# Context products with the outermost frame pair on 64 rows, two parities on the two row halves

**Profiler page.** How to read it: one execution, slowest core, us unless ns; L and a number is a source line. 1 busy time by engine, 2 the same in 40 slices (tenths; PEclk the granted TensorE clock), 3 DMA queues, 4 the chain that set the end, 5 groups by cost and what they waited for, 6 DMA issues and landing times.

```text
span 216.2 us, 4299 instructions
## 1 busy us (share of the span) xinstructions
PE 208.2 (96%) x1453; PEld 170.0 (79%) x1453; DVE 132.5 (61%) x468; ACT 122.2 (57%) x208; POOL 4.5 (2%) x27
## 2 busy tenths in 40 slices
PE   7999999989899999999999999999999999999990
PEld 3899999964469879779779689689699599576750
DVE  1454433435364768868868868858958732877642
ACT  2454334336674386495595594594682896386420
POOL 2000000012200000000000000000000000000000
PEclk9999999999999999999999999999999999999999
DMA  6463530000000000000000000000000000023335
GB/s 151 90 155 66 122 64 0 0 0 0 3 3 0 0 3 0 5 0 0 0 0 0 0 0 0 0 0 0 0 0 0 3 2 0 0 77 113 99 112 171
DMA packets 14868, 6.69 MB, mean 31 GB/s; under 512 B 7912, under 2 KB 14792, under 8 KB 14856
## 3 DMA queue, kind: packets, MB, share of 16 engines
q1 hardware_dynamic: 14568, 6.27, 11.1%
q10 hardware_dynamic: 288, 0.27, 0.4%
HBM read 3.48 MB, written 3.06 MB: 30 GB/s over the span
## 4 chain that ended last, share of the span: by engine, by line
PE 95%; DVE 1%; issue 1%; ACT 1%; DVEq 0%; ACTq 0%
PE bank L493 30%; PE bank L363 15%; PE bank L476 8%; PE bank L477 7%; PE bank L478 7%; PE bank L525 5%; PE bank L316 4%; PE bank L573 3%; PE bank L512 3%; PE bank L513 3%; PE bank L439 2%; PE bank L448 2%; PE bank L333 1%; PE bank L338 1%; PE bank L456 1%
## 5 line engine op out<-in xcount | busy, mean ns | idle before, releaser
L493 PE MATMUL bank<-z,e 128*128 128x129 f32 (+1 forms) x576 | 69.3, 276 | 0.0
L493 PEld LDWEIGHTS bank<-z,e 128*128 128x128 f32 (+1 forms) x576 | 67.3, 190 | 0.9
L676 ACT ACTIVATE e<-bank,shift_c 128x746 f32<-128x746 f32 x48 | 42.3, 882 | 25.4 <-PE bank L478 23.9
L477 PE MATMUL bank<-zt_lo,zt_hi 128*128 128x373 f16 x96 | 30.8, 321 | 0.1
L478 PE MATMUL bank<-zt_hi,zt_lo 128*128 128x373 f16 x96 | 30.8, 321 | 0.0
L476 PE MATMUL bank<-zt_hi 128*128 128x373 f16 x94 | 30.4, 324 | 0.2
L722 ACT ACTIVATE g<-bank,fc_bias 128x374 f32<-128x374 f32 x32 | 15.7, 574 | 11.0 <-PE bank L513 11.0
L637 ACT ACTIVATE y<-bank,bias_c 128x373 f32 (+1 forms) x16 | 9.1, 572 | 20.0 <-PE bank L363 20.0
L795 DVE BATCH_NORM_STATS2 bn<-y (+1 forms) x16 | 8.8, 548 | 17.9 <-ACT y L637 17.9
L690 ACT ACTIVATE n<-h,ln_off,ln_rstd 128x128 f32<-128x128 f32 x48 | 19.3, 487 | 0.0
L929 DVE TENSOR_SCALAR z<-h,ln_mean,ln_rstd 128x128 f32<-128x128 f32 x42 | 11.4, 343 | 10.4 <-ACT h L668 10.4
(11 more groups left out here) (137 smaller groups left out, 295.0 us busy)
## 6 DMA issues: line engine op xcount, KB each, us to landing
out<-r SPq DMA_DIRECT2D x8, 256.0 KB
xin<-in_x SPq DMA_DIRECT2D x8, 160.0 KB
out<-r SPq DMA_DIRECT2D x8, 117.0 KB
xin<-in_x SPq DMA_DIRECT2D x8, 74.4 KB
xin<-in_x SPq DMA_DIRECT2D x16, 32.0 KB
fc_rows<-in_L_ffn_fc_w SPq DMA_DIRECT2D x1, 256.0 KB, 3.2
xin<-in_x SPq DMA_DIRECT2D x8, 29.2 KB
wpad<-in_L_tok_W ACTq DMA_DIRECT2D x1, 200.0 KB, 3.3
```

Of the source, the lines that this page charges most:

```text
L477: nc.tensor.matmul(dst, zt_hi[:, at:at + P], zt_lo[:, cols], start=False, stop=False)
L493: last = nc.tensor.matmul(o_ps[:, par, j * (C + 1):(j + 1) * (C + 1)], e[0:rows, k, tile_cols(i):tile_cols(i) + P], z[zu][0:rows, k, :], s ...
L676: nc.scalar.activation(e[:, i, 0:T].rearrange("p (a n) -> p a n", a=2), s_ps[:, i % 2, :, 0:NP], ACT.Exp, bias=shift_c[:, :]).then_inc(e_o ...
```

**Timings so far.**

| what | value |
|---|---|
| time, median of 3 runs | 218.06 us |
| profiled execution's own time | 219.49 us |
| its span | 216.2 us |
| TensorE matmul busy | 208.2 us (96%) |
| VectorE, ScalarE busy | 132.5 us, 122.2 us |
| share of the chain of waits on PE | 95% |
| of that, context products (L363) | 15% |
| DMA over the span | 6.69 MB, 31 GB/s |

**Computes.**

```python
def _L0_tok_ref(x, W, b, gamma, beta):
    CTX = np.array([-2, -1, 0, 1, 2])
    ...
    idx = vi[:, None] + ctx[None, :]
    g = x[:, idx, :]
    g = g.reshape(B, vi.shape[0], -1)
    y = jnp.einsum('blk,ok->blo', g, W) + b
    y = jax.nn.relu(y)
    ...
```

**Change tried.** Two of the six (parity, pair) products need only 64 rows: for the even parity the last pair has weights for 80 features only, and for the odd one the first pair has. 16 features (64 to 79 of the last pair) move to the gathered piece, which grows from 96 to 112 rows and is filled by two further transfers in each load (`X_DMAS` 5 to 7). The even parity's outer pair then uses rows 0 to 63, the odd parity's first pair rows 64 to 127. From the second batch element on, these products are issued alternately for the two parities, between the remaining products of the even and of the odd parity. The first batch element issues them in place, one parity after the other. The gathered weights are copied with one more copy for each parity.

```diff
-XW = P + SPAN * PB
+HALF = P // 2
+PC = D - HALF
+KB = SPAN * PB + PC
+XW = P + KB
...
-X_DMAS = 5
+X_DMAS = 7
...
+                sp.dma_start(xin[u][:, 0:NB - 1, XW - PC:XW],
+                             x_v[b, SPAN - 1:SPAN - 1 + FULL, HALF:D].rearrange("(j p) n -> p j n", p=P))\
+                  .then_inc(x_in[u], 16)
+                sp.dma_start(xin[u][0:ROWS[-1], NB - 1, XW - PC:XW], x_v[b, FULL + SPAN - 1:NPX, HALF:D])\
                   .then_inc(x_in[u], 16)
...
+                turn0 = isinstance(b, int) and b == 0
+                products = ((w_hi, (xa_hi, xb_hi), x_hi_ok), (w_hi, (xa_lo, xb_lo), x_lo_ok), (w_lo, (xa_hi, xb_hi), None))
+
+                def outer_pair(par, k, start, stop):
+                    w, (xa, _), _ = products[k]
+                    rows = slice(0, HALF) if par == 0 else slice(HALF, P)
+                    s = SPAN - 1 if par == 0 else 0
+                    return nc.tensor.matmul(y_ps[:, par, 0:NPE], w[rows, par, s, :], xa[u][rows, s:s + NPE],
+                                            start=start, stop=stop)
 
                 for par in range(2):
-                    if not (isinstance(b, int) and b == 0):
-                        pe.wait_ge(y_ok, 2 * b - 1 + par)
...
+                    if par == 0 and not turn0:
+                        pe.wait_ge(y_ok, 2 * b - 1)
+                    rows = KB if par == 0 else SPAN * PB
+                    for k, (w, (xa, xb), ready) in enumerate(products):
...
-                        for s in range(SPAN + 1):
...
+                        for s in (par, par + 1):
+                            nc.tensor.matmul(y_ps[:, par, 0:NPE], w[:, par, s, :], xa[u][:, s:s + NPE],
+                                             start=(k == 0 and s == par and (par == 0 or turn0)), stop=False)
+                        if turn0:
+                            outer_pair(par, k, False, False)
...
+                        last = nc.tensor.matmul(y_ps[:, par, 0:NPE], w[0:rows, par, SPAN, :], xb[u][0:rows, :],
+                                                start=False, stop=(k == 2 and (par == 1 or turn0)))
...
+                    if par == 0 and not turn0:
+                        pe.wait_ge(y_ok, 2 * b)
+                        for k in range(3):
+                            last = outer_pair(0, k, False, k == 2)
+                            if k == 2:
+                                last.then_inc(y_mm, 1)
+                            outer_pair(1, k, k == 0, False)
+                    else:
+                        last.then_inc(y_mm, 1)
```

More of the change, by code:

```diff
@@ L69, in tower_kernel @@
         wpad = sb("wpad", [P, WPAD])
-        wb = sb("wb", [P, 2, SPAN, PB])
+        wb = sb("wb", [P, 2, KB])
         bias_c = sb("bias_c", [P, 1])
@@ L89, in tower_kernel @@
         xa_lo = [sb(f"xa_lo{u}", [P, NPX + 1], F32R) for u in range(2)]
-        xb_hi = [sb(f"xb_hi{u}", [SPAN * PB, NPE], F32R) for u in range(2)]
-        xb_lo = [sb(f"xb_lo{u}", [SPAN * PB, NPE], F32R) for u in range(2)]
+        xb_hi = [sb(f"xb_hi{u}", [KB, NPE], F32R) for u in range(2)]
+        xb_lo = [sb(f"xb_lo{u}", [KB, NPE], F32R) for u in range(2)]
         y = sb("y", [C, (B - 1) * T + TPAD])
@@ L138, in tower_kernel @@
         fc2t_ps = bank03[:, 0, 0:KC * CH]
-        xa_ps, xb_ps = bank67[:, 0, 0:NPX], bank67[0:SPAN * PB, 1, 0:NP]
+        xa_ps, xb_ps = bank67[:, 0, 0:NPX], bank67[0:KB, 1, 0:NP]
         y_ps = bank45
@@ L231, in load_x @@
                 at = x_v[b, FULL + 1:FULL + 2, P:PF].offset
-                sp.dma_start(xin[u][0:ROWS[-1], NB - 1, PF:XW].rearrange("p (s n) -> p s n", n=PB),
+                sp.dma_start(xin[u][0:ROWS[-1], NB - 1, PF:XW - PC].rearrange("p (s n) -> p s n", n=PB),
                              bass.AP(tensor=x.tensor, offset=at, ap=[[PF, ROWS[-1]], [PF, SPAN - 1], [1, PB]]))\
+                  .then_inc(x_in[u], 16)
+                sp.dma_start(xin[u][:, 0:NB - 1, XW - PC:XW],
+                             x_v[b, SPAN - 1:SPAN - 1 + FULL, HALF:D].rearrange("(j p) n -> p j n", p=P))\
+                  .then_inc(x_in[u], 16)
+                sp.dma_start(xin[u][0:ROWS[-1], NB - 1, XW - PC:XW], x_v[b, FULL + SPAN - 1:NPX, HALF:D])\
                   .then_inc(x_in[u], 16)
@@ L324, in transpose_w @@
                     pe.wait_ge(wb_ok, 1)
-                nc.tensor.transpose(wt_ps[0:SPAN * PB, par, SPAN, :],
-                                    wb[:, par, :, :].rearrange("p s n -> p (s n)"), ident).then_inc(wt_tr, 1)
+                nc.tensor.transpose(wt_ps[0:KB, par, SPAN, :], wb[:, par, :], ident).then_inc(wt_tr, 1)
             def transpose_x(b, u, turn):
@@ L342, in context_products @@
             def context_products(b, u):
-                for par in range(2):
-                    if not (isinstance(b, int) and b == 0):
-                        pe.wait_ge(y_ok, 2 * b - 1 + par)
[L348 to L351, removed]
+                turn0 = isinstance(b, int) and b == 0
@@ L352, in context_products @@
+                for par in range(2):
+                    if par == 0 and not turn0:
+                        pe.wait_ge(y_ok, 2 * b - 1)
+                    rows = KB if par == 0 else SPAN * PB
+                    for k, (w, (xa, xb), ready) in enumerate(products):
+                        first = turn0 and par == 0 and k == 0
                         if par == 0 and ready is not None and not first:
                             pe.wait_ge(ready, b + 1)
-                        if ready is None and isinstance(b, int) and b == 0:
+                        if ready is None and turn0:
@@ L366, in context_products @@
+                        if turn0:
+                            outer_pair(par, k, False, False)
+                        if first:
+                            pe.wait_ge(x_hi_ok, 1)
+                        last = nc.tensor.matmul(y_ps[:, par, 0:NPE], w[0:rows, par, SPAN, :], xb[u][0:rows, :],
+                                                start=False, stop=(k == 2 and (par == 1 or turn0)))
                         if first:
                             transpose_w(1)
-                    last.then_inc(y_mm, 1)
@@ L369, in context_products @@
-                    if par == 0 and isinstance(b, int) and b == 0:
+                    if par == 0 and not turn0:
[7 more added lines that the diff above has]
+                        last.then_inc(y_mm, 1)
@@ L370, in context_products @@
+                    if par == 0 and turn0:
                         transpose_x(1, 1, 0)
@@ L618, in weights_hi @@
                 nc.scalar.activation(w_hi[:, par, 0:SPAN, :], wt_ps[:, par, 0:SPAN, :], ACT.Copy)
-                nc.scalar.activation(w_hi[0:SPAN * PB, par, SPAN, :], wt_ps[0:SPAN * PB, par, SPAN, :], ACT.Copy)\
+                nc.scalar.activation(w_hi[0:KB, par, SPAN, :], wt_ps[0:KB, par, SPAN, :], ACT.Copy)\
                   .then_inc(w_hi_ok, 1)
@@ L777, in _ @@
                 at = D * (1 - par) + P
-                last = nc.vector.tensor_copy(
-                    wb[:, par, :, :], wpad[:, at:at + SPAN * PF].rearrange("p (s n) -> p s n", n=PF)[:, :, 0:PB])
+                nc.vector.tensor_copy(
+                    wb[:, par, 0:SPAN * PB].rearrange("p (s n) -> p s n", n=PB),
+                    wpad[:, at:at + SPAN * PF].rearrange("p (s n) -> p s n", n=PF)[:, :, 0:PB])
+                at = D * (1 - par) + (SPAN - 1) * PF + HALF
+                last = nc.vector.tensor_copy(wb[:, par, SPAN * PB:], wpad[:, at:at + PC])
             last.then_inc(wb_ok, 1)
@@ L802, in weights_lo @@
                                         w_hi[:, par, 0:SPAN, :].bitcast(FP32), ALU.subtract)
-                nc.vector.tensor_tensor(w_lo[0:SPAN * PB, par, SPAN, :], wt_ps[0:SPAN * PB, par, SPAN, :],
-                                        w_hi[0:SPAN * PB, par, SPAN, :].bitcast(FP32), ALU.subtract)\
+                nc.vector.tensor_tensor(w_lo[0:KB, par, SPAN, :], wt_ps[0:KB, par, SPAN, :],
+                                        w_hi[0:KB, par, SPAN, :].bitcast(FP32), ALU.subtract)\
                   .then_inc(w_lo_ok, 1)
```

**Predicted.** The load queue was taken as the limit: load 4 lands near 25.7 us, 20.8 to 21.6 us of work follow, and the stage ends near 46.9 instead of 45.9 us, later stages unchanged: 219.3 us, range 216.4 to 222.0 us.

**Effect.** The kernel now needs 1.1% more time.

The kernel became slower: 220.55 us (median of 4 runs, 219.68 to 221.28) against 218.41 us (median of 4 runs, among them the three of above), a ratio of 1.0114 with a 95% interval of 1.0083 to 1.0145. The profiled execution took 219.68 us with a span of 217.8 us.

The account below looks back on a forecast made before the run.

Parts of the forecast that it names:

- the load queue would become the limit at load 4: Context-product stage: two added transfers per load, one issue each 0.45 us, make the load queue the limit instead of PE.
- Its last transfer was put at 23.4 us and landing at 25.7 us: Load 4 in the load queue: issues end near 23.4 us instead of 20.06 us, data landing near 25.7 us.
- The added transfers were counted at 0.9 to 1.0 us for each load: Load queue: loads 2 to 4 add 0.9 to 1.0 us each; of loads 0 and 1's 1.9 us, 0.4 remain.
- the 20.06 us from which the forecast started: Load queue before the change: load 4's last transfer goes out at 20.06 us, for transposes at 22.59 us.
- TensorE would stand idle for some 3 us and might lose clock: TensorE in the stage up to 46 us: some 3 us idle, after which its granted clock may fall for a while.
- a pair (two 64-row products, one on each half of the rows) would cost 0.18 to 0.23 us: Context products on TensorE: row halves overlap, so a pair takes 0.18 to 0.23 us, against 173 ns for one product before.
- the pairs save 2.5 to 3.5 us on TensorE: Seven of eight batch elements: 24 products shrink from 4.15 to 3.65 to 3.8 us, saving 2.5 to 3.5 us if PE remains the limit.
- the other seven elements: Context products: the shrinking to 3.65 to 3.8 us is counted in seven of the eight batch elements.
- The end of the stage: From load 4's transposes, 20.8 to 21.6 us of work instead of 23.3 us; stage ends near 46.9 us instead of 45.9 us.
- The time of 219.3 us: Whole kernel: 219.3 us, range 216.4 to 222.0 us; chance of slower 0.51, within 0.5% 0.29, faster by over 0.5% 0.2.
- The later stages: Everything after the stage that ends near 46 us: no change expected.

**Why the prediction was right about the direction and one of two causes, and wrong about its sizes.**

The main cause of the slower time is that TensorE begins the transposes of batch element 4 (counted from 0) 1.9 us later, at 24.32 instead of 22.42 us, and all that follows moves with it. Two delays of nearly the same size, side by side, each bring it there: the load queue, which ended last by 0.35 us, and TensorE's own first batch element.

The load queue (the sync engine's queue, which issues the loads) lacks issue slots. Each transfer usually takes 0.4 to 0.6 us of it, 0.5 KB and 160 KB alike, and two more in each of the first five loads sent load 4's last transfer out 2.52 us later (22.58 instead of 20.06 us). It landed at 24.19 us. With the added transfers alone, and no 64-row product, the kernel took 223.72 us against 218.0 us; with seven small constants moved, besides, from ahead of load 4 to behind the last load, it took 218.5 us. With the first element on 128 rows and all added transfers kept it took 221.54 us; with the constants moved, besides, 217.57 us. (Before the change it took 218.0 to 218.4 us beside these.)

The first batch element was not in the prediction. It issues its six 64-row products one by one between 128-row products, each with about 0.4 us of gaps, so that TensorE was ready for the transposes of element 4 only at 23.97 us. Without the added transfers the kernel still took 219.95 us, and TensorE reached those transposes at 24.28 us.

Undoing one alone gained little or nothing: putting the first element back on 128 rows with the loads as they were gave 221.54 us, and removing the added transfers gave 219.95 us; both together gave 218.41 us, against 220.55 us of the changed kernel.

Point by point:

- That the load queue would become the limit at load 4 was right. Its last transfer was put at 23.4 us and landing at 25.7 us; measured were 22.58 and 24.19 us. The added transfers were counted at 0.9 to 1.0 us for each load, and loads 2 and 3 did take that much longer. Load 4 grew by only 0.5 us (3.31 against 2.84 us from its first to its last issue): the 20.06 us from which the forecast started held one issue of 1.03 us that took 0.41 us after the change. And landing took 1.6 us from the last issue, not 2.3.
- That TensorE would stand idle for some 3 us and might lose clock was wrong for this kernel, where it waited 0.35 us and the granted clock stayed at 1.00 through the stage. The slow first element filled the time. In the kernel without that filling (the added transfers alone) the wait was 2.94 us, and the clock did fall to 0.5 for some 3 us.
- That a pair (two 64-row products, one on each half of the rows) would cost 0.18 to 0.23 us, and the pairs save 2.5 to 3.5 us on TensorE, was the step that failed. The overlap itself is there (a pair each 0.17 us), but entering and leaving the half-row form costs 0.4 us for each set of three pairs, which the forecast left out, and 0.1 us for each element remains. With the loads out of the way, the kernel with pairs took 217.57 us and without them 218.5 us; the stage ended 0.57 us earlier.
- The forecast let only the other seven elements change; the first one, where nothing is paired, lost about 2 us.
- The end of the stage was predicted near 46.9 us, from 45.9 us in the chain of waits; in the same view it came at 47.38 us. That it came so close is luck: the load came 1.5 us earlier than counted, and the products behind it were 1.5 to 2.3 us longer than counted.
- The time of 219.3 us was 1.25 us low, 0.5 us of it in this stage. Part of the rest is the starting point: the profiled execution before the change, from which the stage was counted, began its products 0.47 us later than that of the changed kernel. The later stages did not move, as said.

The Trainium skill, in TensorEngine Tiling (Array Packing), section Tiling Modes, Key Properties, says: "Changing tiling mode (not just tile) drains the TensorE", and that different tiles can load weights and multiply in parallel. The traces agree with both where 64-row and 128-row products meet: inside a set the steps are down to 0.17 us for a pair; at its two ends they are 0.28 and 0.27 us, and the weights there are loaded only once the products before are done. Two more gaps of 0.1 us, one step behind each end, are not told by that sentence, and what makes them stays open.

**What to carry to other kernels.**

Before adding transfers to a load, count the issues ahead of the first load that is just in time: on a queue that never waits, each cost about 0.45 us there, even one of 0.5 KB, and constants that nobody needs yet should go behind. Count what switching between row forms costs as well: here a set of three pairs saved 0.52 us and lost 0.4 us, and a single half-row product amid full-row ones was a loss of 0.4 us. Longer sets should pay better by these numbers; none was run. When two changes of a kernel each seem to explain a delay, undo both together too: here each one alone hid the other.

**What the runs showed of the hardware that was not expected.**

- A wait of 3 us on TensorE cost more than itself. After 2.94 us (added transfers alone) and 3.14 us (first element on 128 rows) of idling, the granted clock went to 0.5 for about 3 us, and the element concerned took 6.4 and 6.2 us instead of 4.8 and 4.7. So TensorE arriving earlier at a late load gained nothing: with the first element on 128 rows the stage ended at 49.73 us instead of 47.22 us in the profiled executions (1 us of it because load 4 itself went out later), and the median was 221.54 us against 220.55 us (their intervals overlap).
- Runs of one kernel differ in this: of four executions with the added transfers alone, three had spans of 220.2 to 221.0 us at a mean granted clock of 0.990 to 0.992, and one had 218.8 us at 0.999.
- An issue that usually takes 0.4 to 0.5 us sometimes took 1.0 to 1.5 us, in different places of the queue: 1.03 us before the change (load 4's first transfer), 1.43 and 1.52 us (the last constant) in the two runs that waited longest, 1.34 and 1.10 us (inside load 4) in the two with the constants last. What it is was not tested.
